# Where the routing's position products and one shared-expert product stand in the order of the first mixture

### What is the reference?

```python
logits = einsum('th,eh->te', x, gate_w)
scores = softmax(logits)
topk_w, topk_idx = top_k(scores, 2)
flat_idx = topk_idx.reshape(-1)
order = argsort(flat_idx)
sorted_e, sorted_t = flat_idx[order], order // 2
starts = cumsum(counts) - counts
pos = arange(T * 2) - starts[sorted_e]            # place of a token within its expert
buf = zeros((16, 128, 256)).at[sorted_e, pos].set(x[sorted_t], mode='drop')
g = silu(einsum('ech,ehi->eci', buf, w_gate))
u = einsum('ech,ehi->eci', buf, w_up)
expert_out = einsum('eci,eih->ech', g * u, w_down)
y = ...  # each token gathers its two rows, weighted
sh = einsum('ti,ih->th', silu(x @ ws_gate) * (x @ ws_up), ws_down)    # shared expert
return y + sh
```

### What was edited?

On TensorE the two position products move from behind the first four shared down units to in front of them. On VectorE the shared product of unit 1 moves from behind the summed selections to in front of them, behind the top 2. Nothing is added or removed.

```diff
                 for u in range(1, NIS):
                     shared_up(u)
-                for u in range(4):
-                    shared_down(u)
                 pe.wait_ge(dve_sel, AT_SELECT)
                 sel = small[4]
                 pos = bank[5][:, P:2 * P]
                 nc.tensor.matmul(pos, tri_lt, sel.rearrange("p t e -> p (t e)"), start=True, stop=False)
                 nc.tensor.matmul(pos[:, E0:], ones, cum.rearrange("p t e -> p (t e)"), start=False, stop=True).then_inc(pe_pos, 1)
+                for u in range(4):
+                    shared_down(u)
                 for u in range(NIS, 2 * NIS):
                     shared_up(u)
...
                 n = topk_select(dve, prob, 2, dve_rt, 5, eqv, sel, m8, i8, i8f)
+                shared(1)
                 dve.wait_ge(dve_rt, n)
                 nc.vector.tensor_copy(cum[:, 0, :], sel[:, 0, :]).then_inc(dve_cum, 1)
                 for t in range(1, NT - 1):
                     dve.wait_ge(dve_cum, t)
                     nc.vector.tensor_tensor(cum[:, t, :], cum[:, t - 1, :], sel[:, t, :],
                                             ALU.add).then_inc(dve_cum if t < NT - 2 else dve_sel, AT_SELECT if t == NT - 2 else 1)
-                for u in range(1, NIS):
+                for u in range(2, NIS):
                     shared(u)
```

### What did one profiled run look like?

How to read it: one execution, slowest core, us unless ns; L and a number is a source line. 1 busy time by engine, 2 the same in 40 slices (tenths; PEclk the granted TensorE clock), 3 DMA queues, 4 the chain that set the end, 5 groups by cost and what they waited for, 6 DMA issues and landing times. The chain is left out here.

```text
span 1173.4 us, 19438 instructions
## 1 busy us (share of the span) xinstructions
PE 1028.0 (88%) x6973; PEld 857.6 (73%) x6973; DVE 794.1 (68%) x1772; ACT 690.0 (59%) x1267; POOL 336.3 (29%) x289
## 2 busy tenths in 40 slices
PE   4679999999999999999999958697287997899996
PEld 2367888878878788888788735586186885688885
DVE  5876767767676768676867685122567995667776
ACT  4267777676767776868677733133547775433332
POOL 5015245354454363534543330502400000000002
PEclk9899999999999999999999979898598998899998
DMA  7231002001020020010000054364210002400001
GB/s 252 91 89 47 8 4 69 4 23 49 6 66 6 4 68 4 24 48 6 22 5 7 1 143 97 103 174 140 62 47 1 1 2 82 126 1 1 1 1 37
DMA packets 55778, 56.47 MB, mean 48 GB/s; under 512 B 5364, under 2 KB 49112, under 8 KB 55683
## 3 DMA queue, kind: packets, MB, share of 16 engines
q1 hardware_dynamic: 54147, 51.17, 14.6%
q0 software_dynamic: 1536, 4.07, 1.1%
HBM read 46.92 MB, written 8.43 MB: 47 GB/s over the span
## 5 line engine op out<-in xcount | busy, mean ns | idle before, releaser
L209 PE MATMUL bank<-hT_hi,halves 128*128 128x256 f32 (+3 forms) x820 | 269.1, 328 | 23.3 <-DVEq L936 10.3
L931 DVE SCALAR_TENSOR_TENSOR arena<-bank,arena 128x255 f32<-128x255 f32 (+2 forms) x576 | 232.8, 475 | 73.4 <-ACT arena L795 73.4
L211 PE MATMUL bank<-hT_hi,halves 128*128 128x256 f32 (+3 forms) x820 | 252.7, 308 | 0.0
L210 PE MATMUL bank<-hT_lo,halves 128*128 128x256 f32 (+3 forms) x820 | 252.4, 308 | 0.0
L209 PEld LDWEIGHTS bank<-hT_hi,halves 128*128 128x128 f32 (+2 forms) x820 | 153.2, 187 | 47.8 <-issue 18.4
L815 ACT ACTIVATE bank<-bank 128x512 f32<-128x512 f32 x192 | 108.5, 583 | 106.7 <-PE bank L677 106.3
L210 PEld LDWEIGHTS bank<-hT_lo,halves 128*128 128x128 f32 (+2 forms) x820 | 153.6, 187 | 10.8 <-issue 1.8
L211 PEld LDWEIGHTS bank<-hT_hi,halves 128*128 128x128 f32 (+2 forms) x820 | 153.1, 187 | 11.1 <-issue 2.7
L945 DVE TENSOR_TENSOR arena<-bank,arena 128x512 f32<-128x512 f32 x192 | 126.5, 687 | 23.7 <-ACT bank L815 16.3
L795 ACT ACTIVATE arena<-bank,arena 128x256 f32<-128x256 f32 x192 | 98.1, 563 | 60.3 <-PE bank L211 60.3
L706 PE MATMUL bank<-arena 128*128 128x256 f32 x512 | 123.0, 384 | 6.4 <-POOL arena L889 6.4
(11 more groups left out here) (291 smaller groups left out, 1968.7 us busy)
## 6 DMA issues: line engine op xcount, KB each, us to landing
arena<-in_L_attn_Wx SPq DMA_DIRECT2D x8, 512.0 KB, 3.6
arena<-in_L_attn_Wz SPq DMA_DIRECT2D x8, 512.0 KB, 5.4
arena<-in_L_attn_Wout SPq DMA_DIRECT2D x8, 512.0 KB, 4.0
arena<-in_L_wmod SPq DMA_DIRECT2D x2, 1536.0 KB, 10.2
arena<-in_L_ffn_w_gate SPq DMA_DIRECT2D x8, 352.0 KB
arena<-in_L_ffn_w_up SPq DMA_DIRECT2D x8, 352.0 KB
arena<-in_L_ffn_w_down SPq DMA_DIRECT2D x8, 352.0 KB
x_slots<-y_acc SPq DMA_DIRECT2D x2, 1024.0 KB, 7.2
```

Of the source, the lines that this page charges most:

```text
L209: nc.tensor.matmul(out, left[0], right[0], start=first, stop=False)
L210: nc.tensor.matmul(out, left[0], right[1], start=False, stop=False)
L211: return nc.tensor.matmul(out, left[1], right[0], start=False, stop=last)
L931: nc.vector.scalar_tensor_tensor(out=acc[:, p_, m % 2, sh:], in0=pair_of(i, p_)[:, (m % 2) * S:(m % 2 + 1) * S - sh], scalar=conv_w[:, ct, ...
```

### How fast was the old version?

| what | value |
|---|---|
| time, median of 3 runs | 1176.37 us |
| the profiled execution's own time | 1175.22 us |
| its span | 1173.4 us |
| TensorE (PE) busy | 1028.0 us, 88% |
| VectorE (DVE) busy | 794.1 us, 68% |
| ScalarE (ACT) busy | 690.0 us, 59% |
| GpSimd (POOL) busy | 336.3 us, 29% |
| granted TensorE clock, mean | 0.945 |

### What was predicted before the run?

The prediction took the chain from position products through slot indices, scatter and read back to the first expert as the bound. Its terms, 7.7 + 1.4 = 9.1 us earlier, were expected to reach the end: 1167.3 us, range 1164.8 to 1170.2.

### Faster or slower?

Change in run time: -0.9%.

The changed kernel takes 1165.25 us (median of 7 runs, 1161.55 to 1167.11), the kernel before 1176.37 us (7 runs, 1172.48 to 1180.43): ratio 0.991, 95% interval 0.9889 to 0.993. That is 11.1 us less by the medians, 8 to 13 us by the interval. The forecast was 1167.3 us with a range of 1164.8 to 1170.2.

A forecast was written before the change was run, and what follows sets the result against it.

The forecast's parts named there:

- The positions leave the down units: Position products run right behind the fourth up product; VectorE takes them up at 724.33 instead of 732.06, 7.7 us earlier.
- One shared product ahead of the sums: In the routing, VectorE does one shared product before the sums, so the fourth up product starts about 1.4 us earlier.
- Both paths arrive together: At the first expert turn, scattered rows and TensorE's shared expert work both arrive at about 750.5; the 8.04 us idle vanishes.
- The gain reaches the end: What follows hangs on the first expert turn, so the gain there was expected to reach the kernel's end.
- the rival: Granted clock falls in the expert products, stretching some 45 us by over 9 us: about 1180 us; slower given 0.03.
- The two forecast terms: The sixteen scatters move forward by 7.7 us from the positions plus 1.4 us from the shared product, 9.1 us together.

### Why was the prediction right, and what it left out?

**The main cause.** The kernel took 11.1 us less, in the main because the two position products no longer stand behind four shared down units of 7.20 us, so that the scatter of token rows starts earlier and the first expert with it. From the start of the top 2 of the routing to the turn, the eight transposes with which TensorE begins the first expert, it was 46.40 us before and is 35.69 us after. With the position products moved alone it was 38.31 us, and the kernel took 1170.15 us, 6.4 us less than before (ratio 0.9934, interval 0.9907 to 0.996). With both parts of the change in place but the scatter held back until the four down units were done, 5.3 us later, the turn came 5.3 us later and the kernel took 1170.33 us (0.9943, 0.9919 to 0.9967). TensorE's order was the changed one there, so it is the start of the scatter that counts. In all eight profiles of this case the turn comes 24.5 to 24.7 us after the first scatter.

**The positions leave the down units, 7.7 us: right.** The forecast let VectorE take up the positions right behind its fourth shared product instead of behind the down units. From VectorE's fourth shared product to the first use of the positions it was 8.42 us and is 0.61 us, 7.8 us less. Their own time was said to cost nothing, since it falls into a wait of TensorE: the idle time in front of the down units went from 1.41 to 0.98 us, and the down units still start right behind the product, 0.75 us after its start in both.

**One shared product ahead of the sums, 1.4 us: right in size, but without effect alone.** The forecast let the fourth up unit, which waits for this product, start 1.4 us earlier, and all behind it too. The fourth up unit starts 5.29 us after the top 2 before and 3.75 us after, 1.5 us less. With this move alone no gain was seen: 1176.81 us against 1176.59 us (1.0004, 0.9983 to 1.0026). In both of its profiles the granted clock fell to its lower level, 1.2 GHz, within the four down units, which took 12.2 and 12.3 us instead of 7.20; with the positions behind them, the first expert came 48.95 and 49.03 us after the top 2, later than without the move. On top of the moved positions the same move shortened it from 38.31 to 35.69 us, and the median went from 1170.15 to 1165.25 us. The forecast added up two savings as if they were independent; in the profiles they are not, because of the clock in the down units. That the clock is also why the median shows no gain is not shown: see what stays open.

**Both paths arrive together: right, with TensorE's share too small.** The forecast had the scattered rows and TensorE's own work on the shared expert ready for the first expert at the same moment. Before, TensorE idled 8.04 us for the scattered rows in front of the first expert; after, 0.64 us, and the last copy of the shared expert ends only 0.24 us before the turn (751.41 + 0.37 against 752.02). The forecast gave TensorE's own work only 1.4 us. It ends 38.36 us after the top 2 before (759.74 - 8.04 - 713.34) and 35.05 us after (752.02 - 0.64 - 716.33), 3.3 us earlier: 1.5 us from the earlier start, 1.35 us from the clock in the fourth up unit, and 0.4 us because the position products now run inside a wait. Without the last two the first expert could not have come this early. With the positions moved alone the turn waited for ScalarE's copy and not for the rows. So no more of this kind is to be had here by earlier scatters alone.

**The gain reaches the end: right.** From the top 2 to the end of the span it is 460.1 us before and 447.2 us after, 12.9 us less, and 12.5 us of them are there at the silu of the first expert. The medians differ by 11.1 us. The profiled execution after came 3.0 us later to the top 2 than that before, in unchanged code; 2.8 us of this are there by 97 us after the start, where the granted clock of the first 100 us was 0.86 against 0.93. It may not be chance: in the profiles of all three kernels that have both parts of the change (as it is, with the scatter held back, with the positions behind the first down unit) this clock was 0.86 and the top 2 came at 716.3 to 718.0 us, and in the other five profiles it was 0.91 to 0.93 and the top 2 came at 713.3 to 714.4 us. If the change brings this with it, it gives some 3 us back ahead of the routing. With one profile of each kernel that is open.

**The clock: the term that was missing, with the wrong sign in the rival.** The forecast took the clock as unchanged and named its fall in the expert products, more than 9 us, as the way to a slower kernel of about 1180 us (9 us on top of 1167.3 would give 1176; 1180 needs 13). It went the other way. Before, the clock fell to its lower level at about 719.9 us in the fourth up unit, behind 2.17 us of idle time, and it was at that level again in the turn behind 8.04 us. After, it is 1.00 throughout from 710 to 760 us. From the start of the up unit to VectorE's fourth product it takes 3.66 us instead of 5.01, and from the start of the turn to the silu 3.32 us instead of 5.14: 3.2 us that no term of the forecast held. The two forecast terms, 9.1 us, measured 9.3, and with the 3.2 us they make the 12.5 us of the profile. By the medians 2.0 us more were gained than forecast, which the interval (8 to 13 us) does not tell from none; the time lies 0.45 us above the lower end of the range, so the main terms of the sum were right, but the time nearly left the range on the side to which the missing clock term pulls. In the expert stage from 760 to 810 us the clock is 0.95 after and 0.96 before, so the rival did not occur.

The wait for the rows in front of the turn is the kind of wait of which the Trainium skill, page "TensorE: Matmul & The Clock Gate", section "Loop structure matters more than you think", says that TensorE idles for a DMA and then runs cold. The traces agree: the eight transposes of the turn took 1.94 us behind 8.04, 5.98 and 2.73 us of idle time, and 1.27 us behind 0.64 us.

**What stays open.** The length of a gap alone does not decide whether the clock falls. Behind the same 1.41 us the four down units took 12.2 and 12.3 us in the two profiles with the shared product moved alone, and 7.20 us in the kernel before, where the clock had already been down in the up unit and was back. No fall is seen either when the positions stood behind the first of the four down units (1.84 us to the positions and 5.38 us for the other three units), although TensorE's order was the same up to the end of that unit, near which the clock fell in the other kernel (1.00 from 723 to 724 us, 0.54 from 724 to 725 us). And in front of the next four down units, those of the second half of the tokens, all eight profiles have this gap and none has a fall. With the shared product moved alone and two idle products of constants put into the gap, which left 0.96 us of it, the down units took 7.20 us, but the time over all runs showed no gain (1.0004, 0.9984 to 1.0023), and the profiled execution was the fastest. So the profile shows that filling the gap went with a full clock, and not that the median owes anything to it.

The page "TensorE: Matmul & The Clock Gate" of the Trainium skill says in section "Part 1: The HAM clock gate", under "What's actually happening", that the monitor of TensorE's activity runs free and does not start anew with the kernel, so that the moment at which the clock rises depends on where the first matmul falls. If the same holds for a fall, the different outcomes behind 1.41 us would fit it; that both profiles of one kernel fell at the same place speaks rather against chance, and no run here isolates it.

### What carries over to other kernels?

When a long transfer chain hangs on a small product, put the product in front of any larger work that does not need its operands, best where its engine waits anyway. Count its worth from the point where the chain ends up waited for: what can be had there is the idle time of the waiting engine (here TensorE's 8.04 us) and what that engine's own work gains (here 3.3 us), and no more. Then look at where the idle times of TensorE lie afterwards. Shortening two of them (2.17 to 0.60 us and 8.04 to 0.64 us) went with a clock that stayed up, worth 3.2 us on top of the 9.3 us; shifting work forward with a gap of 1.41 us left behind it was followed, in its profiles, by a lower clock that cost 5.0 us in the next products, and the time showed no gain. Count stage times from an event in the stage itself, since the two executions came to it 3.0 us apart.

### What did the runs show of the hardware?

Three things were not expected. A gap of 1.41 us in front of the down units was followed by a fall to the lower clock in two profiles of one kernel (12.2 and 12.3 us for 7.20 us of work) and by none in two other kernels with the same gap in the same place. Once down, the clock stayed down although TensorE had no idle time: with the shared product moved alone it was 0.50 from 725 to 737 us, with TensorE busy throughout, while in the kernel before the lower clock of the up unit was over when the down units began, 1.41 us of idle time later. And the delay of a start is not what it costs in the end: with the scatters 2.6 us late, the turn came 2.5 us late, but the first expert's silu 4.7 us, since the turn and the products behind it ran at the lower clock (5.52 us instead of 3.32).
